# Adjacency loads of 4096 columns in place of 2048 in a one-core graph-attention kernel

## What was changed

The four loads of a tile become two, of 4096 columns (2 MB) each, into the same ring: a half covers two neighbouring slots. SyncE issues a half once both of its old chunks have been converted, one by ScalarE and one by VectorE, and the engines that convert wait for the half. The second half of the very last tile still comes in two loads with a semaphore for each. So that this tile can be told apart, the last round of four tiles (on SyncE the last eight) is taken out of the loops and written out.

```diff
+    HALVES = 2
+    HALF = CHUNKS // HALVES
...
-        adj_landed = [sem(f"adj_landed{s}") for s in range(2 * CHUNKS)]
+        adj_landed = [sem(f"adj_landed{s}") for s in range(2 * HALVES)]
+        last_landed = sem("last_landed")
...
+        def is_last(t):
+            return isinstance(t, int) and t == TILES - 1
+
+        def wait_landed(eng, t, b, before, q):
+
+            if is_last(t) and q == CHUNKS - 1:
+                eng.wait_ge(last_landed, 16)
+            else:
+                eng.wait_ge(adj_landed[b * HALVES + q // HALF], 16 * before + 16)
...
-            with eng.Fori(2, TILES // LISTS) as i:
+            with eng.Fori(2, TILES // LISTS - 1) as i:
                 for r in range(LISTS):
                     step(i, r)
+            for r in range(LISTS):
+                step(TILES // LISTS - 1, r)
...
-            def load_tile(turn, a, chunks=range(CHUNKS)):
+            def load_half(turn, a, h):
                 t, b = turn * TURN + a, a % 2
-                for q in chunks:
-                    s = b * CHUNKS + q
-
-                    if is_early(t - 2) or q in VECTOR_CHUNKS:
-                        wait(sp, edges_by_vector, by_vector(t - 2, q))
-                    else:
-                        wait(sp, signs_taken, by_scalar(t - 2, q))
-                    sp.dma_start(adj_ring[:, s:s + 1, :], adj_rows[:, one(turn), a, q * CHUNK:(q + 1) * CHUNK]) \
-                        .then_inc(adj_landed[s], 16)
+                s = b * HALVES + h
+
+                if not is_early(t - 2):
+                    wait_apart(sp, signs_taken, by_scalar(t - 2, h * HALF))
+                wait(sp, edges_by_vector, by_vector(t - 2, h * HALF + 1))
+                if is_last(t) and h == HALVES - 1:
+                    parts, landed = 1, (adj_landed[s], last_landed)
+                else:
+                    parts, landed = HALF, (adj_landed[s],)
+                for c, signal in enumerate(landed):
+                    q = h * HALF + c
+                    sp.dma_start(adj_ring[:, b * CHUNKS + q:b * CHUNKS + q + parts, :].rearrange("p c j -> p (c j)"),
+                                 adj_rows[:, one(turn), a, q * CHUNK:(q + parts) * CHUNK].squeeze(1)).then_inc(signal, 16)
+
+            def load_tile(turn, a):
+                for h in range(HALVES):
+                    load_half(turn, a, h)
...
-                    load_tile(0, 2, range(2 * k - 2, 2 * k))
+                    load_half(0, 2, k - 1)
...
-            with sp.Fori(1, BITS) as turn:
+            with sp.Fori(1, BITS - 1) as turn:
                 for a in range(TURN):
                     load_tile(turn, a)
+            for a in range(TURN):
+                load_tile(BITS - 1, a)
...
-                act.wait_ge(adj_landed[b * CHUNKS + q], 16 * before + 16)
+                wait_landed(act, t, b, before, q)
...
-                    dve.wait_ge(adj_landed[s], 16 * before + 16)
+                    wait_landed(dve, t, b, before, q)
```

## The computation

```python
N = 8192                                   # nodes; 128 features; H = 4 heads of 32
h = jnp.maximum(layernorm(x), 0.0)
wh = jnp.matmul(h, weight).reshape(N, 4, 32)
logit_parent = jnp.einsum('nhf,hf->nh', wh, att_weight[:, :32])
logit_child  = jnp.einsum('nhf,hf->nh', wh, att_weight[:, 32:])
e = leaky_relu(logit_parent[:, None, :] + logit_child[None, :, :], 0.2)
att = softmax(jnp.where(adj[..., None] > 0, e, -9e15), axis=1)
out = x + jnp.einsum('njh,jhf->nhf', att, wh).reshape(N, -1)
```

## Where the time went without the edit

| | before |
|---|---|
| median of 3 runs | 762.37 us (762.05 to 764.35) |
| profiled execution, its own time | 763.06 us |
| span of the profile | 761.2 us |
| busy: VectorE (DVE) | 678.3 us, 89% |
| busy: TensorE (PE) | 561.0 us, 74% |
| busy: ScalarE (ACT) | 546.3 us, 72% |
| busy: GpSimd (POOL) | 472.1 us, 62% |
| bytes moved by DMA | 299.09 MB, mean 393 GB/s |
| share of the chain that ended last in loads of the adjacency | 45% |

### Its profile

How to read it: one execution, slowest core, us unless ns; L and a number is a source line. 1 busy time by engine, 2 the same in 40 slices (tenths; PEclk the granted TensorE clock), 3 DMA queues, 4 the chain that set the end, 5 groups by cost and what they waited for, 6 DMA issues and landing times.

```text
span 761.2 us, 12836 instructions
## 1 busy us (share of the span) xinstructions
PE 561.0 (74%) x2756; PEld 369.0 (48%) x2757; DVE 678.3 (89%) x2804; ACT 546.3 (72%) x663; POOL 472.1 (62%) x397
## 2 busy tenths in 40 slices
PE   1886678776887777787687777877787768767765
PEld 1762345543555555554454453554454445444444
DVE  8957699989999999989889989898989989988983
ACT  2857677778677887778877777778777877887810
POOL 3002677777777777766766666666656765666662
PEclk9996698889888888878879889879887887888987
DMA  8999899999999999999999999999999999999931
GB/s 316 427 419 425 354 408 415 412 413 416 415 413 415 414 416 412 414 413 416 415 414 415 416 415 415 413 416 416 415 414 415 416 414 415 416 414 415 391 95 26
DMA packets 53315, 299.09 MB, mean 393 GB/s; under 512 B 11071, under 2 KB 12735, under 8 KB 20530
## 3 DMA queue, kind: packets, MB, share of 16 engines
q1 hardware_dynamic: 41010, 281.36, 90.1%
q0 software_dynamic: 12288, 17.55, 6.5%
HBM read 298.78 MB, written 8.52 MB: 404 GB/s over the span
## 4 chain that ended last, share of the span: by engine, by line
DMA 55%; DVE 17%; PE 10%; issue 8%; POOL 6%; ACT 3%; POOLq 0%; SPq 0%; DVEq 0%; ACTq 0%
DMA adj_ring<-in_adj_dram 45%; DMA near_all<-table,edge_index 7%; POOL near_all L511 6%; DVE edge L750 4%; PE summed L1303 3%; PE words L1264 3%; DMA table<-near_all 2%; DVE found L792 2%; ACT edge L557 2%; DVE stats L708 2%; PE words L1253 1%; DVE work L739 1%; DMA x_all<-in_x_dram 1%; PE words L1226 1%; DVE work L949 1%
## 5 line engine op out<-in xcount | busy, mean ns | idle before, releaser
L511 POOL DMA_INDIRECT near_all<-table,index x320 | 400.1, 1250 | 254.4 <-issue 223.6
L1264 PE MATMUL words<-edge,eye_bits 128*128 128x512 bf16 x1024 | 274.2, 407 | 0.0
L557 ACT ACTIVATE edge<-adj_ring 128x2048 bf16<-128x2048 f32 x124 | 236.4, 1906 | 31.7 <-DMA adj_ring<-in_adj_dram 27.1
L563 ACT ACTIVATE edge<-edge 128x2048 bf16<-128x2048 bf16 x124 | 236.9, 1910 | 3.9
L750 DVE TENSOR_SCALAR edge<-adj_ring 128x2048 bf16<-128x2048 f32 x132 | 163.6, 1241 | 23.0 <-DMA adj_ring<-in_adj_dram 21.2
L1264 PEld LDWEIGHTS words<-edge,eye_bits 128*128 128x128 bf16 x1024 | 101.3, 113 | 131.6 <-issue 52.4
L1287 PE MATMUL small<-child_more,work 128*128 128x44 f32 x128 | 29.0, 318 | 160.5 <-DVE work L883 160.5
L1303 PE MATMUL summed<-work,eye 128*128 128x128 f32 x640 | 125.6, 369 | 1.0 <-DVE work L953 1.0
L1303 PEld LDWEIGHTS summed<-work,eye 128*128 128x128 f32 x640 | 117.2, 277 | 1.2 <-DVE work L953 1.2
L1287 PEld LDWEIGHTS small<-child_more,work 128*128 128x128 f32 x128 | 22.5, 221 | 164.7 <-DVE child_more L877 164.7
L792 DVE MAX8 found<-words 128x8 int32<-128x256 f32 x256 | 90.9, 417 | 4.8 <-PE words L1264 4.6
(11 more groups left out here) (104 smaller groups left out, 780.2 us busy)
## 6 DMA issues: line engine op xcount, KB each, us to landing
adj_ring<-in_adj_dram SPq DMA_DIRECT2D x256, 1024.0 KB, 17.7
near_all<-table,index POOLq DMA_INDIRECT x320, 5.7
table<-near_all SPq DMA_DIRECT2D x4, 1056.0 KB, 11.8
x_all<-in_x_dram SPq DMA_DIRECT2D x4, 1024.0 KB, 10.9
out_dram<-x_all SPq DMA_DIRECT2D x3, 1024.0 KB, 18.1
near_all<-table,edge_index POOLq DMA_INDIRECT x64, 5.5
out_dram<-x_all SPq DMA_DIRECT2D x1, 512.0 KB, 23.1
out_dram<-x_all SPq DMA_DIRECT2D x1, 256.0 KB, 2.2
```

Of the source, the lines that this page charges most:

```text
L511: pool.indirect_dma_start(near[k][:, s, :], None, table, bass.IndirectOffsetOnAxis(ap=index[k][:, s:s + 1].bitcast(U32), axis=0), bounds_c ...
L557: nc.scalar.activation(edge[b][:, q * CHUNK:(q + 1) * CHUNK], adj_ring[:, b * CHUNKS + q, :], ACT.Sign) \
L563: nc.scalar.activation(edge[b][:, q * CHUNK:(q + 1) * CHUNK], edge[b][:, q * CHUNK:(q + 1) * CHUNK], ACT.Relu).then_inc(edges_by_scalar, 1)
L1264: done = nc.tensor.matmul(words[b][:, h * BANK:(h + 1) * BANK], eye_bits[:, c, :], edge[b][:, at:at + BANK], start=False, stop=(c == BITS ...
```

## Forecast, written ahead of the run

It took the DMA engines to bound the kernel over most of its span: 762.4 us, minus 8 for fewer pieces, plus 1.5 at the tail and 2 at the start, gave 758 us, 8 times in 10 between 749 and 767.

## Timing with the edit

New time over old: 1.0032, so close to no change.

The kernel after takes 765.21 us (median of 12 runs, 762.55 to 766.62) against 762.56 us before (12 runs, 761.59 to 764.35): ratio 1.0032, interval 1.002 to 1.0045, so it is slower by about 2.6 us. The profiled execution took 764.53 us with a span of 762.7 us.

The account below looks back on a forecast made before the run.

Parts of the forecast that it names:

- The large pieces save 8 us, so faster: Adjacency loads, whole kernel: 16,384 fewer row pieces, 16 KB in place of 8 KB, save about 8 us over 16 DMA engines.
- The price of a piece: DMA engines: a row piece costs about 8 ns beside its bytes, from 157 ns for 4 KB and 306 for 8 KB.
- VectorE's 0.6 us of slack per tile: Steady loop, within the counter-case: in some steps the waits use up VectorE's slack of 0.6 us per tile.
- The start can lose up to 2.6 us more: Start, DMA engines already starving: a slot pair released by its slower half loses up to 2.6 us; 2 in the sum.
- The stretch it named, 86 to 95 us: Start of the kernel before: the DMA engines already starve there, 77% busy.
- The later first sign costs 1.5 us at the tail: Last tile: ScalarE's first sign needs 4096 columns, so starts one load, 2.6 us, later; about 1.5 us at the tail.
- a shift of phase: Steady loop: slots are held longer, but two or three 2 MB loads stay queued, so DMA engines don't run dry.
- The prediction's own counter-case, 767 us: Whole kernel: pieces cost only their bytes; waits at both ends and used-up VectorE slack give about 767 us; slower 0.24.

## Looking back

### Why the prediction was wrong

The main cause of the outcome: SyncE now refills a pair of slots only when both old chunks, one of ScalarE's and one of VectorE's, have been converted. With this issue by halves put in alone (loads of 2048 columns, taken one by one as before) the kernel took 766.66 us against 762.38, 4.3 us more; with the landing by halves alone (each load issued as before, but converted only when its whole half was in) it took 762.26. Against that stand the larger row pieces, 16 KB of a row in one load in place of 8. They gave back only 1.9 us, in place of the 8 of the prediction: 767.08 us with both waits of the change and 8 KB pieces, 765.21 with 16 KB pieces.

By one run most of the cost arises at the start, while the pipeline fills: with the change kept and only the first 8 of 64 tiles in chunks as before the kernel took 762.23 us against 765.21. From 57 to 105 us the three profiled kernels that issue by halves moved 376 to 388 GB/s, the four that issue by chunks 394 to 414. How it comes about is read from the timeline and not shown: VectorE stalls on the first edge gather and converts nothing for 12 us, and where a load of 1 MB could go out in that gap on ScalarE's chunk alone, now none does, an estimated 2.5 us of work for the DMA engines. But in the profiled execution of the kernel before, which sent that load, the engines lacked as much there (1.1 MB each, against 415 GB/s), and up to 700 us it and the kernel after moved the same (411 GB/s each). And the start isn't all: with the first 32 tiles in chunks as before, the start ran at 411 GB/s and the kernel still took 764.67 us, 2.0 more than the kernel before.

Point by point:

- "The large pieces save 8 us, so faster": wrong, and the step that failed. The price of a piece was about right (8 ns predicted, 10 ns in a kernel of loads alone, where the rate went from 422 to 429 GB/s, 1.7%). There was luck in it: it was read from two short stretches, 417 GB/s with pieces of mostly 4 KB and 428 with 8 KB, and in the kernel after the same first stretch ran at 428 and the next one, of 16 KB pieces, at 425, from which no price could be read. What failed is the step from a piece's price to the kernel's time, taken at full size. Put on top of the halves' waits, the large pieces moved the time by 1.9 us, and the steady rate rose from 414 to 416 GB/s, 0.5% and not 1.3%. Why so little is open. The DMA engines were as busy in that stretch as before (share 1.01 in both), so they weren't short of loads there. The chain that ended last held 45% of adjacency loads before and 9% after, with the gathers of edges up from 7% to 16%, which speaks for a next limit behind the loads; VectorE's 0.6 us of slack per tile was named in the prediction, but only as a risk.
- What the prediction had no term for: larger pieces make the small transfers wait. GpSimd's gathers landed after 6.4 us in place of 5.7 (those of edges after 6.2 in place of 5.5), and VectorE's wait for the edge gathers grew from 10.3 to 25.2 us; with the waits of the change and 8 KB pieces it was 9.8 us. By the Trainium skill (DMA: Bandwidth & Descriptors, "Queues, rings and completion order") each DMA engine takes turns among the queues and drains a whole packet before it switches. The trace agrees in direction: beside 16 KB pieces, in a kernel of loads and gathers alone, gathers land after 8.5 us, beside 8 KB pieces after 5.7. That this holds back the rest of the 1.3% is not shown: no run took it away alone, and the kernel with only its first 8 tiles in chunks had the same wait (26.4 us) and took 762.23 us, no more than the kernel before.
- "The start can lose up to 2.6 us more": right in its mechanism, a pair of slots released by its slower half, and in that the start pays. The sum took 2 us; with the first 8 tiles in chunks the kernel is 3.0 us faster, and the issue by halves alone costs 4.3 us, so the size was low. The stretch it named, 86 to 95 us, is not where the profiled pair differs (288 GB/s before, 289 after); from 57 to 76 us it is 425 against 394.
- "The later first sign costs 1.5 us at the tail": wrong. Landing by halves alone, with that same delay, took 762.26 us, no slower than the 762.38 of the kernel before (ratio 0.9986 to 1.0008), though ScalarE's waits for the adjacency rose from 27.1 to 80.4 us. In the loop that is a shift of phase, as the prediction said, and nothing measurable of it comes out at the end.
- The sum was 8 saved against 3.5 lost; measured were 1.9 saved against 4.4 lost (767.08 with both waits and small pieces, against 762.64). The range of 749 to 767 us held the time; the direction was wrong. The prediction's own counter-case, 767 us, came closer, but not for its reason: it had a piece cost nothing beyond its bytes, and a piece does cost 10 ns.

What stays open: with the first 32 tiles in chunks the kernel took 764.67 us, 2.4 us more than with only the first 8, so halves that begin in the middle cost something that no run here explains; why a piece saves so little in the steady loop; and by which path the loss at the start reaches the end.

### What to carry to other kernels

When loads are merged, ask what releases the merged buffer: it goes free with the slower of its consumers, and the first place to look is where one of them stalls, here above all the filling of the pipeline. A price per piece that holds for the loads alone (1.7% of the rate here) need not come out in the kernel (0.5%): name what else waits, and how far off the next limit is, before the saving goes into the sum at full size. Larger transfers lengthened the small ones on the same DMA engines here (gathers 6.4 us in place of 5.7); look where such transfers sit in the chain. And before a dip in one trace is called the cause, look for it in the trace of before: here it was there too.

### What the runs showed of the hardware

- The rate still rises beyond pieces of 4 KB: 410, 422 and 429 GB/s with 4, 8 and 16 KB in the loads by themselves, 9 to 10 ns a piece.
- TensorE's granted clock at the very end differs between the profiled executions. The last sum over ten products, in the profiled executions before and after:

```profile
754.87 1.38 PE L1303 MATMUL summed<-work,eye 128*128 128x128 f32 x10 [1.02 <-DVE work L953]
```

```profile
755.00 2.50 PE L1328 MATMUL summed<-work,eye 128*128 128x128 f32 x10 [0.95 <-DVE work L978]
```

The granted clock from 755 to 758 us was 1.00 (2.4 GHz) before and 0.50 (1.2 GHz) after, and TensorE had been busy 5.99 and 6.04 of the 10 us before that. These 1.1 us are most of the 1.5 us between the two profiled spans, so the spans of single executions would have told a wrong story; the medians and the other kernels tell the cause. The kernel with both waits and small pieces also ended at 0.50, with 2.50 us for its last sum; the one with issue by halves alone ended at 0.95, with 1.38 us, and was as slow. Whether the lower clock at the end comes more often with the slow kernels is not shown by one trace of each.
